# One pass over the edges in place of two in the first graph layer of an eight-layer network

## The edit

`edge_attend` takes the place of `edge_max` and `edge_sum` in the first layer. It goes over the 208 quads once, with a running maximum: for each chunk of four quads two pairs of scans, within the tiles and across them, give the maxima, and the sums of the node that goes on from the chunk before are scaled down. Rows of V and K stay in a ring in SBUF until they are summed, and one set of one-hots serves both uses. V is weighed on ScalarE. The queries take the place of `core.x`, which is parked in DRAM by the projection and comes back in `finish_gnn`. A step of TensorE, VectorE and ScalarE lists the older quads' stages and the scans first, the newest quad's one-hot last. The sorter of the projection gets buffers of its own, `SortConstants` is built twice, and the records of the later edge list are spread over the stages anew: none beside the first layer's edges, 50 quads beside the experts of the second mixture and 10 beside a later projection.

```diff
-MOVES = (3, 6, 45, 40, 8, 5, 20, 50, 19)
+MOVES = (3, 6, 45, 8, 5, 15, 40, 14, 50, 10)
...
+                if park_all is not None:
+                    for c in range(T // CH):
+                        sp.dma_start(park_all[c * CH * P:(c + 1) * CH * P, :].rearrange("(t p) d -> p t d", p=P),
+                                     core.x[:, c * CH:(c + 1) * CH, :]).then_inc(parked, 16)
...
+LANE_SLOTS = 7
+LANE_STEP = D + 4
+LANE = (LANE_SLOTS - 1) * LANE_STEP + 2 * D
+LANE_SETS = 2
+APART = float(2 ** 96)
+
+
+def edge_attend(nc, core, L, name, table, queries, acc, scale):
+
+    H, W, n, CQ, U, BK = 4, D, L.quads, 4, 14, 2
+    nt = CQ * Q
+    RW = H * nt
+    SL = 2 * nt + 1
+    AWAY = (LANE_SLOTS - 1) * LANE_SETS
+    assert n % CQ == 0
+    with Phase(nc, name) as ph:
+        ring = ph.sb("ring", [P, LANE_SETS * Q, LANE])
+
+        def rows(q, a, b):
+            at, lane = q // LANE_SETS % LANE_SLOTS * LANE_STEP, q % LANE_SETS * Q
+            return ring[:, lane:lane + Q, at + a:at + b]
+
+        s4 = ph.sb("s4", [P, U, Q, P], BF16)
...
+        whole = dict(unroll=U, lead=n + 16, in_order=True)
+        PER, TE = 15, n * Q
+        half = TE // BK
...
+                def gather(q, slot):
+                    if q >= LANE_SETS:
+                        pool.wait_ge(val_ready, q - LANE_SETS + 1)
+                    if q >= AWAY:
+                        pool.wait_ge(out_done, (q - AWAY + 1) * Q)
+                    pool.sem_inc(taken, 1)
+                    for j in range(Q):
+                        t = q * Q + j
+                        pool.indirect_dma_start(rows(q, 0, 2 * D)[:, j, :], None, table,
+                                                bass.IndirectOffsetOnAxis(ap=L.src[:, t:t + 1], axis=0)
+                                                ).then_inc(got[q % LANE_SETS], 16)
+                steps(pool, n, [(0, gather)], **whole)
...
+                def copy_st(q, slot):
+                    act.wait_ge(st_turned, q + 1)
+                    if q:
+                        act.wait_ge(q_done, q)
+                    act.copy(st[:], stp[:]).then_inc(st_ready, 1)
...
+                def widen(q, slot):
+                    if q >= 2:
+                        act.wait_ge(out_done, (q - 1) * Q)
+                    act.copy(sf[:, q % 2], s4[:, slot]).then_inc(wide_ready, 1)
+                def weigh(q, slot):
+                    c, t0 = q // CQ, q % CQ * Q
+                    act.wait_ge(weight_ready, c + 1)
+                    p = weight[:, c % 2]
+                    for j in range(Q):
+                        for h in range(H):
+                            v = rows(q, h * (W // H), (h + 1) * (W // H))[:, j, :]
+                            act.activation(v, v, ACT.Identity, scale=p[:, h, t0 + j:t0 + j + 1])
+                    act.copy(rows(q, W, W + H), p[:, :, t0:t0 + Q].rearrange("p h t -> p t h")).then_inc(weighed, 1)
+                steps(act, n, [(2, copy_st), (0, repeat), (4, spread), (8, expo), (11, widen), (11, weigh)], **whole)
...
+                def turn_s(q, slot):
+                    pe.wait_ge(s_ready, q + 1)
+                    if q:
+                        pe.wait_ge(st_ready, q)
+                    for j in range(Q):
+                        ins = pe.transpose(stp[:, j, :], s4[:, slot, j, :], core.ident_b[:])
+                    ins.then_inc(st_turned, 1)
+                def query(q, slot):
+                    b = blocks_of(nc, mybir.EngineType.PE, L, q)
+                    pe.wait_ge(st_ready, q + 1)
+                    if q:
+                        pe.wait_ge(prod_own, q)
+                    for j in range(Q):
+                        ins = pe.matmul(qe[:, j, :], st[:, j, :],
+                                        queries[:, ds(b[j], 1), :].rearrange("p o d -> p (o d)"), start=True, stop=True)
+                    ins.then_inc(q_done, 1)
+                def flip(q, slot):
+                    if closes(q):
+                        c = q // CQ
+                        pe.wait_ge(val_ready, q + 1)
+                        if c:
+                            pe.wait_ge(scanned, c * PER)
+                        pe.transpose(score_t, val[:, c % 2].rearrange("p h t -> p (h t)"), core.ident[:])
+                        pe.wait_ge(copied, c + 1)
+                        pe.transpose(dst_t, dst4[:].rearrange("p h t -> p (h t)"), core.ident[:]).then_inc(flipped, 1)
...
+                def collect(q, slot):
+                    pe.wait_ge(wide_ready, q + 1)
+                    pe.wait_ge(weighed, q + 1)
+                    for j in range(Q):
+                        t = q * Q + j
+                        if t >= BK:
+                            pe.wait_ge(acc_own, t - BK + 1)
+                        pe.matmul(o[:, t % BK, 0:W + H], sf[:, q % 2, j, :], rows(q, 0, W + H)[:, j, :], start=True, stop=True
+                                  ).then_inc(out_done, 1)
+                        if j % 2:
+                            yield
+                steps(pe, n, [(12, collect), (4, flip), (5, meet), (6, reach_back), (7, lower), (1, turn_s), (2, query)], **whole)
...
+                def onehot(q, slot):
+                    if q >= U:
+                        dve.wait_ge(wide_ready, q - U + 1)
+                        dve.wait_ge(st_turned, q - U + 1)
+                    dve.tensor_tensor(s4[:, slot], bc(core.row[:], 1, [P, Q, P]),
+                                      bc(L.dst[:, q * Q:(q + 1) * Q], 2, [P, Q, P]), ALU.is_equal).then_inc(s_ready, 1)
+                def score(q, slot):
+                    c, t0 = q // CQ, q % CQ * Q
+                    dve.wait_ge(got[q % LANE_SETS], 16 * Q * (q // LANE_SETS + 1))
+                    dve.wait_ge(q_done, q + 1)
+                    if c >= 2 and q % CQ == 0:
+                        dve.wait_ge(flipped, c - 1)
+                    k = rows(q, W, 2 * W)
+                    dve.tensor_tensor(k, k, qe[:], ALU.mult).then_inc(prod_own, 1)
+                    yield
+                    dve.wait_ge(prod_own, q + 1)
+                    dve.tensor_reduce(val[:, c % 2, :, t0:t0 + Q].rearrange("p h q -> p q h"),
+                                      k.rearrange("p q (h c) -> p q h c", h=H), AX.X, ALU.add).then_inc(val_ready, 1)
+                def within(q, slot):
+                    if not closes(q):
+                        return
+                    c = q // CQ
+                    oc.at(c)
+                    dve.wait_ge(far_ready, c + 1)
+                    oc.mark(dve.tensor_tensor(breaks[:, 1:P], far[:, 0:P - 1], far[:, 1:P], ALU.subtract))
+                    yield
+                    oc.wait()
+                    oc.mark(dve.tensor_tensor_scan(ahead[:], breaks[:, 0:P], score_t, -FAR, ALU.add, ALU.max))
+                    yield
+                    oc.wait()
+                    oc.mark(dve.tensor_tensor_scan(behind[:, ::-1], breaks[:, :0:-1], ahead[:, ::-1], -FAR, ALU.add, ALU.max))
+                def across(q, slot):
+                    if not closes(q):
+                        return
+                    c = q // CQ
+                    assert oc.k == 3
+                    e = by_head(ends[:])
+                    oc.mark(dve.tensor_copy(by_head(cuts[:, 0:H * SL]), bc(cutall[:, c, :], 1, [1, H, SL])))
+                    oc.mark(dve.tensor_copy(e[:, :, 0:1], by_head(final[:])[:, :, SL - 1:SL]))
+                    dve.wait_ge(met, c + 1)
+                    oc.mark(dve.tensor_copy(e[:, :, 1:].rearrange("o h (t k) -> o h t k", k=2), ends_p))
+                    yield
+                    oc.wait()
+                    oc.mark(dve.tensor_tensor_scan(final[:], cuts[:, 0:H * SL], ends[:], -FAR, ALU.add, ALU.max))
+                    yield
+                    oc.wait()
+                    oc.mark(dve.tensor_tensor_scan(final[:, ::-1], cuts[:, :0:-1], final[:, ::-1], -FAR, ALU.add, ALU.max))
+                    yield
+                    oc.wait()
+                    oc.mark(dve.tensor_copy(az.rearrange("o k (h t) -> o k h t", h=H),
+                                            by_head(final[:])[:, :, 1:].rearrange("o h (t k) -> o k h t", k=2)))
+                    oc.mark(dve.tensor_tensor(drop.unsqueeze(2), e[:, :, 0:1], by_head(final[:])[:, :, 0:1], ALU.subtract))
+                    oc.mark(dve.tensor_scalar(first[:], core.row[0:1, :], L.dst[0:1, c * nt:c * nt + 1], None, ALU.is_equal))
...
+                def add(q, slot):
+                    b = blocks_of(nc, mybir.EngineType.DVE, L, q)
+                    if q % CQ == 0:
+                        dve.wait_ge(fade_ready, q // CQ + 1)
+                        if q:
+                            dve.wait_ge(acc_own, q * Q)
+                        a = acc[:, ds(b[0], 1), :]
+                        parts = a[:, :, 0:W].rearrange("p o (h k) -> p (o h) k", h=H)
+                        dve.tensor_tensor(parts, parts, bc(fade, 2, [P, H, W // H]), ALU.mult).then_inc(faded, 1)
+                        whole_a = a[:, :, W:]
```

(99 more changed lines are left out.)

145 lines of the change are left out of this document (140 added, 5 removed).

## What the kernel has to compute

```python
h = _layernorm(x, ln_gamma, ln_beta)
q = (h @ Wq + bq).reshape(N, H, C)
k = (h @ Wk + bk).reshape(N, H, C)
v = (h @ Wv + bv).reshape(N, H, C)
score = jnp.einsum('ehc,ehc->eh', q[dst], k[src]) / np.sqrt(C)
m = jax.ops.segment_max(score, dst, num_segments=N)
ex = jnp.exp(score - m[dst])
denom = jax.ops.segment_sum(ex, dst, num_segments=N)
msg = (ex / denom[dst])[:, :, None] * v[src]
out = jax.ops.segment_sum(msg, dst, num_segments=N).reshape(N, H * C) + h @ Wskip + bskip
return x + jax.nn.relu(out)
```

## The kernel as it stood

| | |
|---|---|
| median of the runs | 10,346.55 us |
| profiled execution, its own time | 10,349.77 us |
| span of the profile | 10,348.0 us |
| PE, DVE, ACT, POOL busy | 66%, 68%, 26%, 52% |
| moved by DMA | 1,294.86 MB, mean 125 GB/s |
| gathers of `edge_max` (L1791, 832 of them) | 796.3 us busy, 664.2 us idle before |
| reductions for the maxima (L2042, 832) | 569.1 us busy, 684 ns each |

### Profiler output for the unedited kernel

The page is one execution under the profiler, slowest core; times in us unless marked ns, Lnnn a source line. Parts: engine busy times, 40 slices in busy tenths (PEclk is TensorE's granted clock), DMA queues, the critical chain, the costliest instruction groups (busy, mean ns, idle before and its releaser), DMA issues. The chain is left out here.

```text
span 10348.0 us, 156159 instructions
## 1 busy us (share of the span) xinstructions
PE 6851.8 (66%) x37413; PEld 5037.8 (49%) x37652; DVE 7055.4 (68%) x19432; ACT 2693.6 (26%) x6593; POOL 5360.5 (52%) x5296
## 2 busy tenths in 40 slices
PE   2356666667883398655565888865955777566289
PEld 1124445444442286344344666654844555354277
DVE  8876888888887575666656888872256777734544
ACT  0111222222332222100022333333223444422322
POOL 0534555556203666677737777744207777241622
PEclk9688888889996599877767877867977888688599
DMA  9215777774442265333321111014653334465355
GB/s 293 86 44 168 224 218 225 220 222 122 134 134 72 85 209 172 100 101 101 101 57 8 9 9 9 9 11 158 215 176 102 104 104 103 108 191 161 75 191 171
DMA packets 812652, 1294.86 MB, mean 125 GB/s; under 512 B 146015, under 2 KB 573751, under 8 KB 811756
## 3 DMA queue, kind: packets, MB, share of 16 engines
q1 hardware_dynamic: 537916, 681.68, 21.1%
q0 software_dynamic: 248352, 553.07, 19.9%
q10 hardware_dynamic: 25744, 53.10, 1.8%
HBM read 966.82 MB, written 329.26 MB: 125 GB/s over the span
## 5 line engine op out<-in xcount | busy, mean ns | idle before, releaser
L3726 POOL DMA_INDIRECT gat_edges_rows<-gat_table,gat_room x1080 | 1086.4, 1006 | 329.4 <-issue 323.3
L1791 POOL DMA_INDIRECT l_max_rows<-pairs,l_max_ix x832 | 796.3, 957 | 664.2 <-ACT l_max_ix L1901 439.5
L2305 DVE TENSOR_TENSOR l_acc<-l_acc,l_sum_o 128x260 f32 (+1 forms) x1664 | 701.3, 421 | 436.9 <-PE l_sum_o L2218 277.4
L1791 POOL DMA_INDIRECT l_sum_rows<-l_feats,l_sum_ix x832 | 826.0, 993 | 310.7 <-issue 223.0
L2218 PE MATMUL l_sum_o<-l_sum_rows,l_sum_s 128*128 128x256 f32 x1664 | 607.9, 526 | 460.0 <-DVE l_sum_s L2261 222.9
L1937 PE MATMUL l_max_qe<-l_acc,l_max_st 128*128 x1664 | 523.1, 469 | 481.0 <-DVE l_max_prod L1992 480.3
L3893 DVE TENSOR_REDUCE gat_edges_top<-gat_edges_mx 128x4 f32<-128x512 f32 x1080 | 733.2, 682 | 64.3 <-PE gat_edges_mx L3797 60.7
L3507 PE MATMUL m_ffn_yp<-m_ffn_w2b,m_ffn_ht 128*128 128x256 f32 x3200 | 739.4, 384 | 45.3 <-ACT m_ffn_ht L3529 44.6
L3497 PE MATMUL m_ffn_hp<-m_ffn_xt,m_ffn_w1b 128*128 128x256 f32 x3200 | 737.5, 384 | 6.3 <-DVE m_ffn_xt L3544 3.6
L2218 PEld LDWEIGHTS l_sum_o<-l_sum_rows,l_sum_s 128*128 128x128 f32 x1664 | 412.7, 262 | 648.9 <-DVE l_sum_s L2261 307.3
L3529 ACT ACTIVATE m_ffn_ht<-m_ffn_hp,m_ffn_b1t 128x256 f32<-128x256 f32 x800 | 379.4, 475 | 1176.4 <-PE m_ffn_hp L3497 1175.7
(11 more groups left out here) (838 smaller groups left out, 17153.8 us busy)
## 6 DMA issues: line engine op xcount, KB each, us to landing
along<-l_max_rows SPq DMA_DIRECT2D x208, 512.0 KB, 4.4
l_sum_rows<-along SPq DMA_DIRECT2D x208, 512.0 KB, 3.6
m_ffn_w1b<-in_L_ffn_W SPq DMA_DIRECT2D x108, 512.0 KB, 4.3
m_ffn_w2b<-in_L_ffn_W SPq DMA_DIRECT2D x108, 512.0 KB, 3.5
sorted_rows<-count_main_zero ACTq DMA_DIRECT2D x1, 51858.0 KB, 238.1
m_ffn_xs<-sorted_rows SPq DMA_DIRECT2D x196, 258.0 KB, 3.4
m_ffn_w1b<-in_L_ffn_w SPq DMA_DIRECT2D x32, 1024.0 KB, 6.3
m_ffn_w2b<-in_L_ffn_w SPq DMA_DIRECT2D x32, 1024.0 KB, 5.2
```

The lines of the kernel that those rows point to most:

```text
L1791: pool.indirect_dma_start(rows[:, j, :], None, table, bass.IndirectOffsetOnAxis(ap=ix[:, j:j + 1], axis=0)).then_inc(sem, 16)
L2305: dve.tensor_tensor(a, a, o[:, j, 0:R].unsqueeze(1), ALU.add).then_inc(acc_own, 1)
L3726: pool.indirect_dma_start(rows[:, q % RR, j, :], None, table, bass.IndirectOffsetOnAxis(ap=L.src[:, t:t + 1], axis=0)).then_inc(got[q % GS ...
```

## Measured

Run time went down by 5.5%.

The kernel after takes 9,776.6 us (median of 8 runs, 9,769.0 to 9,794.0) against 10,345.6 us before (8 runs): a ratio of 0.9449, with a 95% interval of 0.9439 to 0.9460. That is 569 us less. The profiled execution took 9,794.25 us; its span is 9,792.5 us.

A forecast was written before the change was run, and what follows sets the result against it. VectorE was taken to bound both old loops of the first layer, 2,284 us; a fused loop at 6.5 us a quad saves 932 us. 10,346 - 932 + 80 = 9,494 us; predicted 9,490 us, between 9,270 and 9,800 us.

The forecast's parts named there:

- What bounds the loops: First layer's two old loops: bound by VectorE with little slack, 1,465 and 819 us, together 2,284 us.
- What the operations cost: New loop, per quad: VectorE about 6.0 us, ScalarE about 5.7 us, GpSimd's four gathers 3.8 us.
- How the engines wait for each other: New loop: two engines near 6 us waiting in turn give 6.5 us a quad, 1,352 us, 932 us less.
- ScalarE's weighing: New loop, theory of the experiments: weighing, 3.9 us a quad, is in the chain that sets the pace; no chance given.
- The two banks for the sums: New loop, theory of the experiments: TensorE's third and fourth tile wait for additions around the 1.2 us product; no chance given.
- The way to the other side: New loop: chunks wait for the scans' serial chain, ring full; 11 us a quad, 10,430 us; slower had chance 0.03.
- What is given back: Parking and fetching x, second set of sort constants, and records moved beside later stages: 80 us in all.

The follow-up runs named there:

- both edits: Against the kernel after: queries ahead of the scans' small matmuls on TensorE, and two additions in a row on VectorE; 9,577.9 us, ratio 0.9260 to the kernel before.
- TensorE's order alone: Against the kernel after: TensorE issues the turn of the one-hots and the queries ahead of the scans' small matmuls; 9,591.5 us, ratio 0.9272 to the kernel before.

## Looking back

### Why the prediction was right in direction and too low by 287 us

The forecast was 9,490 us, between 9,270 and 9,800 us; the kernel took 9,776.6 us, 23 us inside the upper end. The direction is earned. The size rests on one term of the sum, the pace of the new loop, which was forecast at 6.5 us a quad and measured at 8.2 us.

**What bounds the loops.** The prediction priced the two old loops at 7.04 and 3.94 us a quad, 2,284 us. Between the first one-hot and the last sum they took 2,337 us; the 53 us more lie between the loops and at their ends. It called both bound by VectorE with little slack: VectorE was busy for 87% and 90% of them. This step held.

**What the operations cost.** The prediction put VectorE at 6.0 us and ScalarE at 5.7 us a quad. The new loop showed 5.2 us of busy time on each. The single prices were near: the product 1.21 us, the additions 0.41 us, sixteen activations of 64 columns in 3.92 us where 4.0 us was expected, scans of 0.41 to 0.47 us. VectorE's durations do add up to 6.0 us a quad (11.25 operations), but most operations start about 0.08 us before the record of the one ahead of them ends, so that they fill 5.2 us. This step held, on the high side. TensorE was not priced, although it turned out the busiest, with 6.1 us a quad at a granted clock of 0.82.

**How the engines wait for each other.** This is the step that failed. The prediction said that two engines near 6 us, waiting on each other over single buffers, would give 6.5 us a quad, half a microsecond above the busiest; it gave no working for that half. Measured were 8.2 us. The main cause of the distance is a wait at the head of TensorE's step: the small matmuls that carry the scans' results stand there, ahead of the queries and the sums, and wait for the last scan operation of VectorE's step, and in its next step VectorE, after one one-hot, needs the first of those sums. Three steps of four took 8.1 to 9.7 us, the fourth, without scans, 5.7 us. With those small matmuls reading a constant, so that TensorE's idle time before them went from 202.3 to 0.6 us, and all the scans still done (their maxima not used), the kernel took 9,457.8 us, 319 us less than the 9,776.6 us of the change, and a quad 6.6 us. With the queries put ahead of the small matmuls, and the computation complete, it took 9,591.5 us, 185 us less. With the constant the pace fell by 1.56 us a quad (8.17 to 6.61 us), 322 us over 207 quads, nearly all of the 339 us by which the loop fell short of its forecast (932 us less expected, 593 us less measured).

Of those 1.56 us about half is TensorE's shorter idle time, 0.75 us, and half its shorter busy time, 0.8 us: with the wait went more than half of the time at the lower clock (granted clock 0.82 in the loop of the change, 0.92 without the wait). In the kernel of the change the queries (eight records a quad) took 2.9 us a quad in the mean, against 1.95 us in a step without scans; with the wait gone they took 2.3 us. The prediction had half a microsecond for waits of every kind and nothing for the clock.

The Trainium skill, PSUM — Partial Sum Buffer, section Engine vs sequencer instructions, says that the queues of ScalarE, VectorE and GpSimd are strictly first in, first out, and that matmuls start and complete in program order. The trace of the changed kernel agrees: TensorE idled 2.04 us before a matmul of 0.37 us, and the queries behind it started only after it.

**The rivals.** ScalarE's weighing is not in the chain that sets 8.2 us: with 4 of its 16 activations a quad left the kernel took 9,758.4 us. The two banks for the sums are worth 0.4 us in a step without scans (5.7 to 5.2 us with two additions in a row), but that edit alone made the kernel slower, 10,011.5 us, as TensorE then idled longer at the head of the steps with scans (498.9 us in all, against 202.3 us) and its granted clock fell from 0.82 to 0.73. With both edits it took 9,577.9 us, 14 us less than with TensorE's order alone.

**The way to the other side.** The prediction named the scans' serial chain through the engines as what could make the kernel slower, at 11 us a quad with the ring of rows full. The engines were the right ones, but the cost came by another way. Steps reached 9.6 and 9.7 us in two of four, and the ring had no part in it: GpSimd did wait 213.5 us for places in the ring, but VectorE waited only 11.0 us for gathers in the whole loop. What the chain cost was its place in TensorE's step.

**What is given back.** 80 us were forecast for parking, the second set of constants and the records moved elsewhere. The trace shows 37 us: 40 us before the loop's first one-hot, 12 us gained right behind the loop and some 10 us lost in the later stages. This term had no source; it was too large by 43 us, which hid part of the error in the loop. That was luck: with the loop as measured and 80 us given back, the time would have been about 9,820 us, above the range.

**Where the gain comes from.** It fits VectorE's work: 924 us less in all, as the reductions for the maxima (569 us), the second set of one-hots (142 us) and the weighing (253 us) left it and the scans came. This is read from the two traces; no run took the pieces out one by one.

### What to carry to other kernels

When two loops are fused, price the order inside a step and not only each engine's sum: an in-order engine that begins its step with an operation that needs the other engine's last one makes the two run one after the other, however many steps apart their stages lie. Put work that has its inputs ready ahead of such a handover on both sides, and look at the steps by their kind: a mean of 8.2 us hid steps of 5.7 and 9.7 us. Leave no engine unpriced, and price TensorE's matmuls at both clocks: here waits brought the lower one, and it cost about as much as the idle time itself.

### What the runs showed of the hardware

In these runs TensorE's clock went down with the waits and added to their cost. Of its two levels (1.2 and 2.4 GHz) the same eight records of queries took 1.95 to 1.99 us at the higher and 3.73 to 3.78 us at the lower. The granted clock was 1.00 up to 1,543.5 us and 0.50 from 1,543.6 us in a step of the changed kernel, in which TensorE stood still for the 2.04 us up to 1,544.50 us; with the small matmuls reading a constant it was 1.00 up to 1,518.2 us and 0.50 from 1,518.4 us, behind two waits of 0.96 and 1.08 us. The granted clock in the loop was 0.73, 0.82, 0.90 and 0.92 in the runs with 9.2, 8.2, 7.3 and 6.6 us a quad. The two-level clock agrees with the Trainium skill, TensorE: Matmul & The Clock Gate, section What's actually happening.

A scan costs more than other operations of its shape. Groups by shape of the kernel after:

```profile
L2906 DVE TENSOR_TENSOR_SCAN l_edges_behind<-l_edges_breaks,l_edges_ahead 64x128 f32<-64x128 f32 x52 | 21.2, 408 | 0.0
...
L2947 DVE TENSOR_TENSOR l_edges_far<-l_edges_turned,l_edges_behind 64x128 f32<-64x128 f32 x52 | 14.3, 275 | 0.0
```

That is 408 ns for a scan over 128 columns against 275 ns for a subtraction.

A small edit that shortens one engine's step can lengthen the loop: two additions in a row shortened the steps without scans by 0.4 us and cost the kernel 235 us, more than half of it as the same matmuls at the lower clock.
